# Attention: inverse denominators as two f16 parts on neighbouring rows, spread by one f16 product inside the key and value product

### Which function is being tuned?

```python
h = L0_tok(x)
h = h + attn(layernorm(h))
h = h + ffn(layernorm(h))

def attn(x, Wq, bq, Wk, bk, Wv, bv, Wo, bo):       # 16 heads of 32, 4 key/value heads
    q, k, v = x @ Wq + bq, x @ Wk + bk, x @ Wv + bv
    xq, xk = rope(q), rope(k)                      # rounded to bf16; k and v repeated 4 times
    qk = where(causal, einsum('bhtd,bhsd->bhts', xq, xk), -inf)
    attn = softmax(qk, axis=-1) * 512 ** (-0.5)
    return einsum('bhts,bhsd->bhtd', attn, v) @ Wo + bo
```

### Which lines change?

The reciprocal is still taken in f32 on 128 rows. Each denominator stands in 8 equal rows (`COPIES`); two more VectorE operations turn `rden` into `rden_p`, which is `part * rden_hi + rden` in f16, with a factor `part` of 0 on the first row of each eight and -1 on the others: the first row holds the f16 rounding of the inverse, and its neighbour the remainder. The spreading matrix is bf16 with two ones in each column instead of one, and its product takes the f16 `rden_p` instead of the f32 `rden`. The denominators are scaled by 1/128 and the output scale takes that back. The product moves from before the key and value projection to inside it, ahead of its last quarter. In ScalarE's order the copy of the transposed maxima goes ahead of the rounding of the output; in VectorE's order the storing of keys and values goes ahead of the scaled output.

```diff
@@ -101,7 +101,8 @@
             low = lambda name, shape, dt=F32: split.enter_context(nc.sbuf_tensor(name, shape, dt))
             high.update(bqkv=low("bqkv", [P, D + 2 * KV]), bo_bc=low("bo_bc", [P, D]), rope=low("rope", [P, 2, HD]),
                         ones=low("ones", [P, T], BF16), den_ones=low("den_ones", [P, REP, HD]),
-                        spread=low("spread", [P, REP, NG, HD]), nm_s=low("nm_s", [P, REP, NG, HD], BF16),
+                        spread=low("spread", [P, REP, NG, HD], BF16),
+                        part_s=low("part_s", [P, P * REP // HD]), nm_s=low("nm_s", [P, REP, NG, HD], BF16),
                         const_in=signal("const_in"), consts=signal("consts"),
                         gathered=[signal(f"gathered{i}") for i in range(len(GROUPS) - 1)],
                         row_done=signal("row_done"), q_tr=signal("q_tr"), q_stored=signal("q_stored"),
@@ -112,7 +113,7 @@
 
 
 def token_table_phase(nc, block, signal, x_ids, ids, emb, W1, b1, W2, b2, w_gu, Wq, Wk, Wv, Wo, table, ident, identb, w_gu_t, h,
-                      bq, bk, bv, bo, rope_dram, bqkv, bo_bc, rope, ones, den_ones, spread, nm_s, const_in, consts, gathered,
+                      bq, bk, bv, bo, rope_dram, bqkv, bo_bc, rope, ones, den_ones, spread, part_s, nm_s, const_in, consts, gathered,
                       row_done, q_tr, q_stored, wqkv_lo_done, wo_lo_done,
                       wqkv_raw, wo_raw, wqkv_hi, wqkv_lo, wo_hi, wo_lo, mask_s, mask_t, NB, T, V, E, CB, D, VC, KD, RB, H2, KV, HD, NG, REP, **_):
 
@@ -287,11 +288,17 @@
             nc.gpsimd.memset(ones[:], 1.0)
             nc.gpsimd.memset(den_ones[:], 0.0)
             nc.gpsimd.memset(spread[:], 0.0)
+            nc.gpsimd.memset(part_s[:], -1.0)
             nc.gpsimd.memset(nm_s[:], 0.0).then_inc(consts, 1)
             pool.wait_ge(consts, 1)
             for r in range(REP):
-                nc.gpsimd.memset(den_ones[:, r, r * COPIES:(r + 1) * COPIES], 1.0)
+                nc.gpsimd.memset(den_ones[:, r, r * COPIES:(r + 1) * COPIES], 1.0 / T)
+            nc.gpsimd.affine_select(out=part_s[:], in_=part_s[:], compare_op=ALU.not_equal, fill=0.0, base=0,
+                                    pattern=[[-COPIES, P // COPIES]], channel_multiplier=1)
             nc.gpsimd.affine_select(out=spread[:], in_=spread[:], compare_op=ALU.not_equal, fill=1.0, base=0,
+                                    pattern=[[-COPIES, REP], [-HD, NG], [0, HD]], channel_multiplier=1).then_inc(consts, 1)
+            pool.wait_ge(consts, 2)
+            nc.gpsimd.affine_select(out=spread[:], in_=spread[:], compare_op=ALU.not_equal, fill=1.0, base=-1,
                                     pattern=[[-COPIES, REP], [-HD, NG], [0, HD]], channel_multiplier=1).then_inc(consts, 1)
             for c in range(2, CB):
                 spread_embedding(c)
@@ -513,7 +520,7 @@
 
 
 def attention_phase(nc, block, signal, wqkv_hi, wqkv_lo, wo_hi, wo_lo, ident, identb,
-                    bqkv, bo_bc, rope, ones, den_ones, spread, nm_s, const_in, consts, gathered,
+                    bqkv, bo_bc, rope, ones, den_ones, spread, part_s, nm_s, const_in, consts, gathered,
                     row_done, q_tr, q_stored, wqkv_lo_done, wo_lo_done,
                     mask_s, mask_t, h, h_stats, h_mean, h_std, h_rstd,
                     NB, T, D, KD, KV, HD, NH, NG, REP, CB, H2, **_):
@@ -522,7 +529,7 @@
     QK = D + KV
     PARTS = 3
     COPIES = HD // REP
-    OUT_SCALE = float(D) ** -0.5
+    OUT_SCALE = float(D) ** -0.5 / T
 
     with ExitStack() as ctx:
         sb = lambda name, shape, dt=F32: ctx.enter_context(nc.sbuf_tensor(name, shape, dt))
@@ -546,6 +553,9 @@
         nm_t = sb("nm_t", [P, REP, T], BF16)
         p = sb("p", [P, NG, REP, T])
         rden = sb("rden", [P, T])
+        rden_hi = sb("rden_hi", [P, T], F16)
+        rden_p = sb("rden_p", [P, T], F16)
+        part = sb("part", [P, 1])
         scale = sb("scale", [P, REP, T])
         o_f = sb("o_f", [P, REP, T])
         o_hi = sb("o_hi", [P, REP, T], F32R)
@@ -571,6 +581,7 @@
         nmt_mm, nmt_out = sem("nmt_mm"), sem("nmt_out")
         st_mm, p_done = sem("st_mm"), sem("p_done")
         den_mm, rden_done, spread_mm, scale_done = sem("den_mm"), sem("rden_done"), sem("spread_mm"), sem("scale_done")
+        inverse_done, rounded_done, part_done = sem("inverse_done"), sem("rounded_done"), sem("part_done")
         pv_mm, o_done, ohi_done, olo_done = sem("pv_mm"), sem("o_done"), sem("ohi_done"), sem("olo_done")
         y_mm, bo_done, h_done = sem("y_mm"), sem("bo_done"), sem("h_done")
         h_st, h_agg, h_eps, h_std_done, h_rstd_done = sem("h_st"), sem("h_agg"), sem("h_eps"), sem("h_std_done"), sem("h_rstd_done")
@@ -704,9 +715,10 @@
                     output_deviations(0, 4, 1)
                 if not is_first(n):
                     store_scale(n - 1)
+                store_nmt(n)
+                if not is_first(n):
                     for half in range(2):
                         round_output(n - 1, half)
-                store_nmt(n)
                 if has_second(n):
                     project_x(n + 2)
                 for half in range(2):
@@ -823,7 +835,12 @@
 
             def invert(n):
                 dve.wait_ge(den_mm, n + 1)
-                nc.vector.reciprocal(rden[:], den_bank(n)).then_inc(rden_done, 1)
+                nc.vector.reciprocal(rden[:], den_bank(n)).then_inc(inverse_done, 1)
+                dve.wait_ge(inverse_done, n + 1)
+                nc.vector.tensor_copy(rden_hi[:], rden[:]).then_inc(rounded_done, 1)
+                dve.wait_ge(rounded_done, n + 1)
+                nc.vector.scalar_tensor_tensor(out=rden_p[:], in0=rden_hi[:], scalar=part[:, 0:1], in1=rden[:],
+                                               op0=ALU.mult, op1=ALU.add).then_inc(rden_done, 1)
 
             def output(n, half):
                 dve.wait_ge(pv_mm, n + 1)
@@ -879,12 +896,11 @@
                 if not is_last(n):
                     rotate_sin(n + 1)
                     rotate_query(n + 1)
+                if not is_last(n):
+                    store_kv(n + 1, 1 - b)
                 if not is_first(n):
                     for half in range(2):
                         output(n - 1, half)
-                if not is_last(n):
-                    store_kv(n + 1, 1 - b)
-                if not is_first(n):
                     for half in range(2):
                         split_output(n - 1, half)
                 if not is_last(n):
@@ -935,7 +951,9 @@
             rotate_key(0)
             split_x(1)
             statistics(5, 7)
-            dve.wait_ge(consts, 2)
+            dve.wait_ge(consts, 3)
+            nc.vector.tensor_reduce(part[:], part_s[:], AX.X, ALU.max).then_inc(part_done, 1)
+            dve.wait_ge(part_done, 1)
             steps(dve, step)
 
             handed.update(invert=invert, output=output, split_output=split_output, residual=residual,
@@ -953,16 +971,19 @@
                     last = nc.tensor.transpose(ps_x1[:, k * T:(k + 1) * T], xn[:, k * P:(k + 1) * P], ident[:])
                 last.then_inc(xt_mm, 1)
 
-            def product(out, c0, c1, done):
+            def product(out, c0, c1, done, between=None):
                 for k in range(KD):
+                    if k == KD - 1 and between is not None:
+                        spread_inverse(between)
                     for i, (x, w) in enumerate(((x_hi, wqkv_hi), (x_lo, wqkv_hi), (x_hi, wqkv_lo))):
                         last = nc.tensor.matmul(out, x[:, k], w[:, k, c0:c1], start=(k == 0 and i == 0),
                                                 stop=(k == KD - 1 and i == 2))
                 last.then_inc(done, 1)
 
-            def project_kv(n):
+            def project_kv(n, between=None):
+
                 pe.wait_ge(xlo_done, n + 1)
-                product(ps_x1[:, 0:2 * KV], D, NQKV, kv_mm)
+                product(ps_x1[:, 0:2 * KV], D, NQKV, kv_mm, between)
 
             def project_q(n):
                 pe.wait_ge(xlo_done, n + 1)
@@ -1036,7 +1057,7 @@
                 pe.wait_ge(rden_done, n + 1)
                 for r in range(REP):
                     last = nc.tensor.matmul(spread_bank(n)[:, r],
-                                            spread[:, r].rearrange("p g d -> p (g d)"), rden[:], start=True, stop=True)
+                                            spread[:, r].rearrange("p g d -> p (g d)"), rden_p[:], start=True, stop=True)
                 last.then_inc(spread_mm, 1)
 
             def output(n, r):
@@ -1056,9 +1077,10 @@
                     project_q(n + 1)
                 if not is_first(n):
                     values(n - 1, 1 - b)
+                if is_last(n):
                     spread_inverse(n - 1)
-                if not is_last(n):
-                    project_kv(n + 1)
+                else:
+                    project_kv(n + 1, None if is_first(n) else n - 1)
                 transpose_max(n)
                 scores_t(n)
                 if has_second(n):
```

(2 more changed lines are left out.)

### What does the profiler show before the change?

One profiled execution on the slowest core, in us unless ns is written; L12 is line 12 of the kernel. 1 busy time (PEld: TensorE's weight loads), 2 busy tenths in 40 slices (PEclk: granted clock), 3 DMA queues, 4 the chain that ended last, 5 costly groups with the idle time before them and its releaser, 6 DMA issues.

```text
span 747.4 us, 13651 instructions
## 1 busy us (share of the span) xinstructions
PE 713.3 (95%) x4741; PEld 390.2 (52%) x4741; DVE 498.2 (67%) x895; ACT 374.3 (50%) x537; POOL 150.9 (20%) x143
## 2 busy tenths in 40 slices
PE   8999999878999999999898899999999999999997
PEld 4444444655666666666553454444544454444443
DVE  2877778696898777887777896984245532554651
ACT  5666667315435435344366665673156722666310
POOL 6000000361221221211103331442023310333000
PEclk9999999998999999999999999999999999999999
DMA  8688885360000001000001110000000000000011
GB/s 266 191 224 273 225 257 193 100 169 1 2 1 2 2 0 57 0 0 0 2 1 49 36 57 28 1 1 12 31 15 0 0 21 36 0 0 1 0 57 56
DMA packets 25768, 44.24 MB, mean 59 GB/s; under 512 B 5216, under 2 KB 7040, under 8 KB 25728
## 3 DMA queue, kind: packets, MB, share of 16 engines
q1 hardware_dynamic: 24448, 39.52, 17.1%
q0 software_dynamic: 1280, 4.20, 2.0%
HBM read 31.12 MB, written 12.58 MB: 58 GB/s over the span
## 4 chain that ended last, share of the span: by engine, by line
PE 85%; DVE 7%; ACT 4%; issue 2%; DMA 1%; POOL 0%; DVEq 0%; ACTq 0%; POOLq 0%
PE p_row L476 15%; PE ps_gate L1549 13%; PE ps_up L1549 12%; PE ps_x L959 9%; PE ps_y L1471 7%; PE ps_den L1048 6%; PE ps_den L1038 2%; PE ps_den L1026 2%; DVE rden L826 2%; PE ps_gate L1479 2%; PE ps_y L1479 2%; PE ps_up L1479 2%; PE ps_s L982 1%; PE ps_x L953 1%; PE p_hid L462 1%
## 5 line engine op out<-in xcount | busy, mean ns | idle before, releaser
L476 PE MATMUL p_row<-h,act_t 128*128 128x512 f32 x256 | 114.6, 596 | 0.0
L1222 POOL TENSOR_TENSOR wqkv_raw<-wqkv_raw 128x512 f32<-128x512 f32 x56 | 76.1, 1360 | 126.6 <-ACT wqkv_raw L1288 126.6
L1549 PE MATMUL ps_gate<-x_hi,w_gu_t 128*128 128x512 f16 x256 | 97.8, 382 | 1.1 <-DVE x_lo L1314 1.1
L1549 PE MATMUL ps_gate<-x_lo,w_gu_t 128*128 128x512 f16 x256 | 98.0, 383 | 0.0
L1549 PE MATMUL ps_up<-x_hi,w_gu_t 128*128 128x512 f16 x256 | 97.3, 380 | 0.0
L1549 PE MATMUL ps_up<-x_lo,w_gu_t 128*128 128x512 f16 x256 | 97.0, 379 | 0.0
L1406 DVE TENSOR_TENSOR hid<-ps_up,wqkv_raw 128x512 f32<-128x512 f32 (+1 forms) x64 | 44.2, 690 | 67.7 <-ACT wqkv_raw L1267 34.7
L476 PEld LDWEIGHTS p_row<-h,act_t 128*128 128x128 f32 x256 | 46.8, 190 | 51.0 <-issue 51.0
L1288 ACT ACTIVATE wqkv_raw<-hid 128x512 f32<-128x512 f32 (+1 forms) x64 | 40.3, 629 | 40.5 <-DVE hid L1406 40.1
L681 ACT COPY scale<-ps_den 128x512 f32<-128x512 f32 x15 | 8.8, 587 | 91.5 <-PE ps_den L1038 91.5
L1249 ACT CAST hn_hi<-hn_f 128x512 f32 (+1 forms) x64 | 39.3, 616 | 25.7 <-DVE hn_f L1321 22.0
(11 more groups left out here) (201 smaller groups left out, 1400.4 us busy)
## 6 DMA issues: line engine op xcount, KB each, us to landing
h<-in_L_ffn_w_gate_up_dram SPq DMA_DIRECT2D x16, 512.0 KB, 6.8
token_table<-h SPq DMA_DIRECT2D x32, 256.0 KB, 3.8
h<-in_L_tok_W_dram SPq DMA_DIRECT2D x7, 1024.0 KB, 8.1
qp_raw<-in_L_ffn_w_proj_dram SPq DMA_DIRECT2D x8, 512.0 KB, 3.7
out_dram<-wo_raw SPq DMA_DIRECT2D x16, 256.0 KB, 2.0
b_bc<-in_L_tok_b_dram SPq DMA_DIRECT2D x8, 256.0 KB, 5.8
h<-in_L_tok_W_dram SPq DMA_DIRECT2D x4, 256.0 KB, 3.9
wqkv_raw<-in_L_attn_Wq_dram SPq DMA_DIRECT2D x1, 1024.0 KB, 6.8
```

The source lines that it names most:

```text
L476: last = nc.tensor.matmul(p_row[:, j % 2], act_t[:, c % 2, m, j * P:(j + 1) * P], w2[:, c % 2, m], start=(m == 0), stop=(m == KD - 1))
L1222: nc.gpsimd.tensor_tensor(acc, acc, sq[:, b], ALU.add).then_inc(acc_done, 1)
L1549: last = nc.tensor.matmul(bank[:, b], w_gu_t[:, k, bass.ds(col, P)], x[:, m % 2, k], start=(k == 0 and x is x2_hi), stop=(k == KD - 1 and ...
```

### How long did it take before?

| | |
|---|---|
| time, median of 3 runs | 749.33 us (749.32 to 753.09) |
| profiled execution, own time / span | 749.18 us / 747.4 us |
| busy, share of the span | PE 95%, DVE 67%, ACT 50%, POOL 20% |
| attention's middle, 195 to 380 us: busy | PE 178.13 us, DVE 148.76 us, ACT 80.84 us |
| granted TensorE clock there | 1.00 |
| chain that ended last | PE 85%, DVE 7%, ACT 4%, issue 2% |
| in it, DVE `rden` (the reciprocal) | 2% |

### What was predicted before the run?

The prediction took TensorE as the bound in the middle of attention; ten steps of 0.4 us gave 4 us, with early steps, last two blocks and setup at zero, hence 745.2 us, range 742.0 to 748.3.

### What happened to the run time?

The edit saved 0.77% of the run time.

The changed kernel took 745.66 us (median of 8 runs, 742.20 to 747.44) against 750.33 us for the kernel before (8 runs, 748.22 to 754.34). The ratio is 0.9923 with a 95% interval of 0.9896 to 0.9950: faster, by 3.8 to 7.8 us. The profiled execution took 742.32 us, with a span of 740.6 us.

A forecast was written before the change was run, and what follows sets the result against it.

The forecast's parts named there:

- TensorE bounds the kernel there, and 0.8 to 0.9 us a step come free: Middle of attention: TensorE busy 178.13 of 185 us; f16 spreading product and vanished wait free about 0.8 to 0.9 us a step.
- The forecast's rows: Spreading product in each step: 1.16 us of f32 matmuls after a 0.22 us wait for the reciprocal; f16 priced at 0.40 us.
- Nine matmuls cover the two added VectorE operations: Inside the key and value product: nine matmuls cover VectorE's two added operations, so the 0.22 us wait for the reciprocal vanishes.
- VectorE's longer line takes a piece back: Attention steps: output some 0.5 us later after the spreading, exponentials only about 0.4 us earlier; step 0.4 us shorter, not 0.8.
- the 0.58 us of the forecast: VectorE between reciprocal and rotation: two added operations of 128 columns, about 0.29 us each.
- The exponentials release the last quarter of the output projection, and so set the step: Attention step: exponentials ended at 311.61 and released that quarter at 311.85, TensorE close behind; step about 0.4 us shorter.
- Ten middle steps of 0.4 us: Attention without the early steps and the end: ten steps each shorter by 0.4 us, 4 us in all.
- Nothing from the early steps, since VectorE becomes the bound: Four or five early steps: VectorE, with 0.36 us idle before the residual, gets 0.58 us more and becomes the bound; nothing counted.
- The end counted as zero: Last two blocks, and the setup: a faster product against a longer VectorE chain, counted as zero.
- The sum: Whole kernel: ten steps of 0.4 us, 4 us gained, giving 745.2 us.
- The rival that VectorE's added time would be exposed in every step: Every step: VectorE's 0.58 us exposed, TensorE's freed time becomes waits; 0.15 us lost in 15 steps, 751.5 us; no separate chance.

### Why was the prediction right, and which of its steps missed?

The prediction was 745.2 us (742.0 to 748.3); 745.66 us was measured, against 750.33 us before. The main cause is TensorE's: the time from the start of the value product to the end of the key and value projection fell from 3.68 to 2.80 us in each middle step, since the spreading product is four short f16 matmuls in place of an f32 product that the trace records as eight, and no longer waits for the inverse. Of these 0.88 us, 0.61 us reached the step, which fell from 13.53 to 12.92 us.

- **TensorE bounds the kernel there, and 0.8 to 0.9 us a step come free: right.** 0.88 us were freed. (The forecast's rows, 1.16 and 0.22 us less 0.40 us, add up to 0.98 us; busy times of matmuls overlap, and it gave no reason for the lower figure.) The placement was worth 0.28 us and f16 0.60 us: with the f32 product kept in the new place the same stretch took 3.40 us, and the step 13.38 us. The Trainium skill, "FP8 and Floating Point Precision" (TensorE Precision Notes), says that true FP32 takes four passes through the array. The trace agrees: from its start to that of the next matmul the f32 product took 0.91 us (305.05 to 305.96), the f16 one 0.21 us (301.37 to 301.58), 4.3 times less.
- **Nine matmuls cover the two added VectorE operations: right.** The parts were ready at 301.16, the product came at 301.37. With the product put back ahead of the projection it waited 0.90 us, and the step took 13.57 us: the place is a condition of the gain.
- **VectorE's longer line takes a piece back: right, but sized too large.** The forecast had the scaled output 0.5 us later, the exponentials 0.4 us earlier, and the step 0.4 us shorter. Measured from the start of the value product, the output came 0.33 us later (3.66 against 3.33 us) and the exponentials 0.65 us earlier (5.22 against 5.87 us); the step was 0.61 us shorter. (The forecast counts the output "after the spreading", but its sum is that of VectorE's line from the reciprocal on: 3.41 against 3.08 us, the same 0.33 us.) The two operations cost more than the 0.58 us of the forecast, since the rotation now starts 0.74 us later behind the reciprocal (1.61 against 0.87 us). But its first part ran 0.21 us faster (0.79 against 1.00 us from its start to the next operation), and from there to the output it took 1.01 in place of 1.21 us, with the stored keys and values now in it, since they filled the idle 0.52 us. With the two operations taken out (one f16 part only) the middle step took 12.74 us: they cost 0.18 us of the 0.80 that TensorE could have given.
- **The exponentials release the last quarter of the output projection, and so set the step: this link failed.** In neither trace does that quarter wait: TensorE goes from the transposes of the rotated block straight into it (311.59 to 311.85 before, 306.44 to 306.71 now), 0.24 and 0.32 us after the exponentials ended. From the first output matmul to the next maxima it took 4.15 us before and 4.16 us now. What took the 0.3 us back lies ahead of the first output matmul: the wait for the low part of the output (`o_lo`), 0.18 us in each of the eight middle steps, and small gaps. With one f16 part that wait was gone from the middle steps.
- **Ten middle steps of 0.4 us: mis-sized.** The eight intervals of the middle fell from 108.27 to 103.34 us, 4.93 us or 0.62 each.
- **Nothing from the early steps, since VectorE becomes the bound: the step that failed.** VectorE did become the bound there, but at 13.02 to 13.26 us against 13.53, not at the old length. The forecast looked at one idle stretch, 0.36 us before the residual. The timeline has two more in such a step, 0.33 us before the scaled output and 0.20 us before the reciprocal. Besides, an operation that waits does not overlap the one before it, and one that does not wait starts some 0.08 us before that one's end here (the residual at 215.54, with the statistics busy to 215.62). From one maxima to the next (204.05 to 217.58 before, 203.10 to 216.13 now) the two operations added 0.80 us, and 1.30 us came back: up to the reciprocal 0.07, the rotation 0.21, from it through storing and output 0.26, the low part of the next input 0.19, ahead of the residual 0.45 and of the maxima 0.12. The five intervals from step 1 to step 6 gave 2.4 us in all (0.75, 0.52, 0.50, 0.27 and 0.38).
- **The end counted as zero: nearly.** From the last maxima to the feed-forward part it took 18.84 us against 18.48. TensorE waited 1.80 us for the inverse instead of 1.15, and the granted clock then fell from 1.00 to 0.50 for 3.4 us.
- **The sum** was 4 us, taken from a median of 749.33 us over 3 runs; the two traces differ by 7.32 us in attention, the medians of 8 runs by 4.67 us, and the ratio's interval spans 3.8 to 7.8 us. That the median came within 0.5 us of the forecast is in part luck: the early steps' 2.4 us were left out and the middle's gain was set a third too low. Runs of one kernel range over 5 to 6 us; part of that arises ahead of attention, whose first maxima came between 160.8 and 165.2 us in eight traces. What moves it was not looked into.

The rival that VectorE's added time would be exposed in every step (751.5 us) did not come true, but it was near: with both orders put back, so that the scaled output stands ahead of the storing again, TensorE waited some 0.8 us a step for the stored values (6.6 us in eight waits) and the step took 13.53 us (753.46 us in all). The orders alone on the kernel before gave 13.52 us, the f16 product alone 13.54 us. So neither of these two parts gains alone, taking away f16 costs 0.46 us of the step, and taking away either place or orders costs all 0.61 us. The new place alone, with the f32 product and the old orders, was not run, nor was one of the two orders alone.

### What carries over to other kernels?

Where one engine bounds a loop and the others follow close behind, a cheaper operation may gain, as here, only together with what hides its preparation and with the order of the engines that must follow sooner; test such a change with parts left out, since each part alone may measure as nothing. To price added work on an engine, sum all its idle stretches in one step, not the one nearest to the change. Compare steps inside the trace when the whole kernel scatters by more than the effect.

### What did the runs show of the hardware?

- An f32 reciprocal of 128x128 from PSUM took 0.96 us on VectorE, a cast to f16 of the same shape 0.23 to 0.60 us, and the two-input operation with f16 result 0.35 us.
- The pair of `r_sin` operations took 0.96 us where GpSimd's `r_cos` still ran for 0.34 us of it (before: GpSimd from 303.98 to 305.25, the pair from 304.91), and 0.75 us where GpSimd was done (after: GpSimd ended at 300.69, the pair began at 301.08); with one f16 part, where they overlap by 0.26 us again, it took 0.89 us. The Trainium skill, "GPSIMD Engine Reference" (Key points), says that GpSimd shares its SBUF interfaces with VectorE, with contention for VectorE instructions of two SBUF inputs. These rows agree, but no run took the GpSimd operation away.
- TensorE's granted clock fell from 1.00 to 0.50 in the last step of all five kernels with the f16 product, and stayed at 1.00 there in all three with the f32 product (one trace each). In the changed kernel the idle stretches before the fall were 1.80 and 0.43 us, with the short product between them, and it stood at 0.50 for 3.4 us; with one f16 part they were 1.15, 0.38 and 0.37 us, and again 3.4 us; with both orders old it was 6.8 us. In the kernel before, idle stretches of 1.15 and 1.53 us with the longer f32 product between them left it at 1.00. So the cheaper product may itself have a part in the fall; which idle time or work decides it was not tried. While it was at 0.50, an output matmul of 512 columns was busy for up to 0.80 us in place of 0.50.
